# Two column groups of heads in one slot of the values' output, in a two-layer conditioned transformer

## The edit

The output of the product with the values holds two column groups in each slot of 32 partitions, on 20 of them. The stationary of a head has 20 columns: for the even group the values and the ones stand in the first ten and zeros in the last ten, for the odd group the other way round, and the two matmuls of a slot accumulate into one output. So the output has 256 columns for each batch row instead of 512; ScalarE copies 256, and two transposes instead of four bring it back. The number of matmuls with the values stays. ScalarE copies the values from PSUM in two instructions, one for each parity. GpSimd clears v_aug at the start and writes the ones, which VectorE did before. The projection's bias row moves to the second half, and the host lays the columns of the values' weight and the rows of the projection's weight out in the new order. All four order strings are new.

```diff
--- before.py
+++ after.py
@@ -27,6 +27,9 @@
 MROW = PARTS
 MSK = 16384.0
 HALVES = 4
+
+
+VROW = HD + 1
 
 
 
@@ -53,21 +56,21 @@
 ORDER = {
-    "POOL": ("xx001210213200030311201012022004111222431135532236453336337677555444559944888669677667aa77b88ba8"
...
+    "POOL": ("x0011021233000021301011011104422122513452320332533326637647447555488599686697776a9a979498ab8b889"
...
@@ -163,20 +166,20 @@
         rstd = each("rstd", [128, 2], F32)
         h_cat = each("h_cat", [128, 2, CAT], F16)
         hT = each("hT", [MAIN, 3, TOK], F16)
-        v_aug = each("v_aug", [128, 2, H, HD + 1], F32)
+        v_aug = each("v_aug", [128, 2, 2, H // 2, 2 * VROW], F32)
         qk_cat = each("qk_cat", [128, 2, 2 * H, SLOT], F16)
         qkT = each("qkT", [128, 2, 2 * NG, 128], F16)
         mx = each("mx", [128, 2, NJ, NG], F32)
         probs = each("probs", [128, 2, NJ, NG, 128], F32)
         rden = each("rden", [128, 2, H], F32)
-        o_nat = each("o_nat", [128, 2, 2, HALF + 1], F32)
+        o_nat = each("o_nat", [128, 2, D + 1], F32)
         onT = each("onT", [HALF + 1, 2, 2, 128], F32)
         ff_rest = each("ff_rest", [128, TOK], F32)
         ps = [ctx.enter_context(nc.psum_tensor(f"ps{s}", [128, 2, 512], F32)) for s in range(STREAMS)]
 
         def o_rows(s, b):
 
-            return qkT[s][:, b, :, :].rearrange("p c t -> p (c t)").bitcast(F32)
+            return qkT[s][:, b, 0:NG, :].rearrange("p c t -> p (c t)").bitcast(F32)
 
         def ff_rows(s, m, n):
 
@@ -186,7 +189,8 @@
             return unit[:, (m % 2) * TOK:(m % 2 + n) * TOK]
 
         def heads_of(s, b):
-            return ps[s][:, b, :].rearrange("p (h e) -> p h e", h=H)
+            slots = ps[s][:, b, 0:256].rearrange("p (a e) -> p a e", a=2 * NJ)
+            return slots[:, :, 0:2 * VROW].rearrange("p a (i e) -> p a i e", i=2)
 
         const_in, sel_in, c_in = sem("const_in"), sem("sel_in"), sem("c_in")
         x_in = [sem(f"x_in{n}") for n in range(3)]
@@ -275,8 +279,11 @@
                                         channel_multiplier=1).then_inc(ident_ok, 1)
                 for s in range(STREAMS):
                     nc.gpsimd.memset(qk_cat[s][:, :, :, PARTS:SLOT], 0.0).then_inc(fill_ok, 1)
-                pool.wait_ge(fill_ok, STREAMS)
+                    nc.gpsimd.memset(v_aug[s][:, :, :, :, :], 0.0).then_inc(fill_ok, 1)
+                pool.wait_ge(fill_ok, 2 * STREAMS)
                 for s in range(STREAMS):
+                    for i in range(2):
+                        nc.gpsimd.memset(v_aug[s][:, :, i, :, i * VROW + HD], 1.0).then_inc(fill_ok, 1)
                     nc.gpsimd.memset(qk_cat[s][:, :, H:2 * H, MROW], MSK).then_inc(fill_ok, 1)
                 yield
 
@@ -394,9 +401,10 @@
                 h_rows(H_ATT)
                 yield
                 act.wait_ge(qkv_ps[s], at(n, 2, 2))
-                nc.scalar.activation(v_aug[s][:, :, :, 0:HD],
-                                     ps[s][:, :, 2 * D:3 * D].rearrange("p b (h d) -> p b h d", h=H),
-                                     ACT.Copy, scale=1.0 / WS)
+                for i in range(2):
+                    nc.scalar.activation(v_aug[s][:, :, i, :, i * VROW:i * VROW + HD],
+                                         ps[s][:, :, 2 * D + i * HALF:2 * D + (i + 1) * HALF].rearrange(
+                                             "p b (a d) -> p b a d", d=HD), ACT.Copy, scale=1.0 / WS)
                 nc.scalar.copy(qk_cat[s][:, :, :, 0:HD],
                                ps[s][:, :, 0:2 * D].rearrange("p b (h d) -> p b h d", d=HD)).then_inc(qk_hi[s], 1)
                 yield
@@ -417,7 +425,7 @@
                     yield
                 for b in range(2):
                     act.wait_ge(av_ps[s], at(n, 2, b + 1))
-                    nc.scalar.copy(o_rows(s, b), ps[s][:, b, :]).then_inc(oT_sb[s], 1)
+                    nc.scalar.copy(o_rows(s, b), ps[s][:, b, 0:256]).then_inc(oT_sb[s], 1)
                     yield
                 for b in range(2):
                     act.wait_ge(onT_ps[s], at(n, 2, b + 1))
@@ -447,8 +455,7 @@
                 nc.vector.memset(sc_sb[:, :, :], 1.0).then_inc(ones_ok, 1)
                 for s in range(STREAMS):
                     nc.vector.memset(h_cat[s][:, :, 0:3 * EDGE].rearrange("p b (e c) -> p b e c", e=3)[:, :, :, 0:PAD], 1.0).then_inc(ones_ok, 1)
-                    nc.vector.memset(v_aug[s][:, :, :, HD], 1.0).then_inc(ones_ok, 1)
-                    nc.vector.memset(o_nat[s][:, :, :, HALF], 1.0).then_inc(ones_ok, 1)
+                    nc.vector.memset(o_nat[s][:, :, D], 1.0).then_inc(ones_ok, 1)
                     nc.vector.memset(ff_rest[s][64:128, :], 1.0).then_inc(ones_ok, 1)
                 dve.wait_ge(sel_in, 16)
                 nc.vector.tensor_copy(sel[:, :], selc[:, :]).then_inc(sel_ok, 1)
@@ -585,13 +592,13 @@
                 for b in range(2):
                     dve.wait_ge(on_ps[s], at(n, 2, b + 1))
                     heads = heads_of(s, b)
-                    nc.vector.reciprocal(out=rden[s][:, b, :], in_=heads[:, :, HD]).then_inc(on_ok[s], 1)
+                    nc.vector.reciprocal(out=rden[s][:, b, :].rearrange("p (a i) -> p a i", i=2),
+                                         in_=heads[:, :, :, HD]).then_inc(on_ok[s], 1)
                     dve.wait_ge(on_ok[s], at(n, 4, 2 * b + 1))
                     nc.vector.tensor_tensor(
-                        o_nat[s][:, b, :, 0:HALF].rearrange("p c (h d) -> p c h d", d=HD),
-                        heads[:, :, 0:HD].rearrange("p (c h) d -> p c h d", c=2),
-                        rden[s][:, b, :].rearrange("p (c h) -> p c h", c=2).unsqueeze(3).broadcast_to([128, 2, H // 2, HD]),
-                        ALU.mult).then_inc(on_ok[s], 1)
+                        o_nat[s][:, b, 0:D].rearrange("p (a i d) -> p a i d", i=2, d=HD), heads[:, :, :, 0:HD],
+                        rden[s][:, b, :].rearrange("p (a i) -> p a i", i=2).unsqueeze(3).broadcast_to(
+                            [128, 2 * NJ, 2, HD]), ALU.mult).then_inc(on_ok[s], 1)
                     yield
                 gated(0)
                 yield
@@ -627,8 +634,8 @@
                 yield
                 pe.wait_ge(sel_ok, 1)
                 pe.wait_ge(consts_ok, 2)
-                pe.wait_ge(ones_ok, 1 + 4 * STREAMS)
-                pe.wait_ge(fill_ok, 2 * STREAMS)
+                pe.wait_ge(ones_ok, 1 + 3 * STREAMS)
+                pe.wait_ge(fill_ok, 5 * STREAMS)
                 yield
                 ada(0, 1)
                 yield
@@ -735,31 +742,33 @@
                     if layer == 0:
                         pe.wait_ge(cut_ok[s], at(n // 2, HALVES, 2 * b + 2))
                     for g in range(NG):
+                        a, i = g // 2, g % 2
                         for j in range(NJ):
-                            last = nc.tensor.matmul(ps[s][SLOT * j:SLOT * j + HD + 1, b, g * 128:(g + 1) * 128],
-                                                    v_aug[s][:, b, NJ * g + j, :], probs[s][:, b, j, g, :],
-                                                    start=True, stop=True, skip_group_check=True)
+                            last = nc.tensor.matmul(ps[s][SLOT * j:SLOT * j + 2 * VROW, b, a * 128:(a + 1) * 128],
+                                                    v_aug[s][:, b, i, NJ * a + j, :], probs[s][:, b, j, g, :],
+                                                    start=(i == 0), stop=(i == 1), skip_group_check=True)
                     last.then_inc(av_ps[s], 1)
                     yield
                 for b in range(2):
                     pe.wait_ge(oT_sb[s], at(n, 2, b + 1))
-                    for g in range(NG):
-                        last = nc.tensor.transpose(ps[s][:, b, g * 128:(g + 1) * 128],
-                                                   o_rows(s, b)[:, g * 128:(g + 1) * 128], ident[:, :])
+                    for a in range(2):
+                        last = nc.tensor.transpose(ps[s][:, b, a * 128:(a + 1) * 128],
+                                                   o_rows(s, b)[:, a * 128:(a + 1) * 128], ident[:, :])
                     last.then_inc(on_ps[s], 1)
                     yield
                 for b in range(2):
                     pe.wait_ge(on_ok[s], at(n, 4, 2 * b + 2))
                     for c in range(2):
-                        last = nc.tensor.transpose(ps[s][0:HALF + 1, b, c * 128:(c + 1) * 128],
-                                                   o_nat[s][:, b, c, :], ident[:, :])
+                        rows = HALF + c
+                        last = nc.tensor.transpose(ps[s][0:rows, b, c * 128:(c + 1) * 128],
+                                                   o_nat[s][:, b, c * HALF:c * HALF + rows], ident[:, :])
                     last.then_inc(onT_ps[s], 1)
                     yield
                 pe.wait_ge(wp_in[layer], 32)
                 for b in range(2):
                     pe.wait_ge(onT_sb[s], at(n, 2, b + 1))
                     for c in range(2):
```

(33 more changed lines are left out.)

## The computation

```python
mod = silu(c) @ Wa + ba                       # shift, scale, gate for both halves of a layer
h = norm(x) * (1 + sc_msa) + sh_msa           # layer norm, modulated
q, k, v = heads(h @ Wq), heads(h @ Wk), heads(h @ Wv)      # 16 heads of 9
w = softmax(q @ k.T / 3 (+ causal mask in layer 0))
o = concat(w @ v)                              # 128 x 144 for each batch row
x = x + g_msa * (o @ Wp + bp)
h = norm(x) * (1 + sc_mlp) + sh_mlp
x = x + g_mlp * (act(h @ W1 + b1) @ W2 + b2)   # silu in layer 0, gelu in layer 1; 576 hidden
```

## Baseline

| | us |
|---|---|
| time, median of 3 (363.24 to 364.28) | 363.65 |
| the profiled execution's own time | 360.66 |
| its span | 358.9 |
| TensorE (PE) busy | 315.2 (88%) |
| TensorE weight load (PEld) busy | 222.7 (62%) |
| VectorE (DVE) busy | 246.6 (69%) |
| ScalarE (ACT) busy | 214.1 (60%) |
| GpSimd (POOL) busy | 127.6 (36%) |

### Profiler output for the unedited kernel

How to read it: one execution, slowest core, us unless ns; L and a number is a source line. 1 busy time by engine, 2 the same in 40 slices (tenths; PEclk the granted TensorE clock), 3 DMA queues, 4 the chain that set the end, 5 groups by cost and what they waited for, 6 DMA issues and landing times.

```text
span 358.9 us, 9311 instructions
## 1 busy us (share of the span) xinstructions
PE 315.2 (88%) x3840; PEld 222.7 (62%) x3856; DVE 246.6 (69%) x646; ACT 214.1 (60%) x341; POOL 127.6 (36%) x242
## 2 busy tenths in 40 slices
PE   3894968997999698999999889999699999889995
PEld 0332536675777376677777647577466778667874
DVE  3769796728745975888675976787647587876540
ACT  3354356861696357769874447543956856687711
POOL 5211143815363222222342255523744234202240
PEclk9999699999899588999999989999879999999998
DMA  6922000000000000000100000000000000000001
GB/s 176 267 64 59 0 2 3 3 2 2 1 2 2 0 2 2 3 2 2 36 2 2 17 18 2 2 2 1 3 2 2 2 3 2 17 4 2 2 0 51
DMA packets 6818, 6.84 MB, mean 19 GB/s; under 512 B 648, under 2 KB 6072, under 8 KB 6776
## 3 DMA queue, kind: packets, MB, share of 16 engines
q1 hardware_dynamic: 6776, 6.24, 6.5%
HBM read 5.06 MB, written 1.18 MB: 17 GB/s over the span
## 4 chain that ended last, share of the span: by engine, by line
PE 63%; DVE 17%; ACT 9%; issue 5%; POOL 3%; DMA 1%; POOLq 0%; SPq 0%; DVEq 0%
PE ps L781 10%; PE ps L792 10%; PE ps L739 8%; DVE mx L572 7%; PE ps L675 6%; PE ps L763 4%; ACT probs L414 3%; PE ps L747 3%; PE ps L684 3%; PE ps L703 3%; PE ps L621 3%; PE ps L650 3%; PE ps L727 3%; PE ps L698 2%; PE ps L712 2%
## 5 line engine op out<-in xcount | busy, mean ns | idle before, releaser
L572 DVE TENSOR_REDUCE mx<-ps 128x8 f32<-128x1024 f32 x64 | 77.3, 1214 | 17.4 <-PE ps L703 17.2
L414 ACT ACTIVATE probs<-ps 128x1024 f32<-128x1024 f32 x64 | 65.7, 1033 | 16.1 <-PE ps L727 15.8
L302 POOL TENSOR_TENSOR x_all<-x_all,ln 128x288 f32<-128x288 f32 x32 | 25.3, 792 | 63.5 <-DVE ln L547 63.2
L319 POOL TENSOR_SCALAR_AFFINE_SELECT probs<-probs 128x1024 f32<-128x1024 f32 x32 | 34.8, 1092 | 29.0 <-ACT probs L414 28.6
L781 PE MATMUL ps<-hT,w 112*128 112x256 f16 (+1 forms) x320 | 43.6, 286 | 1.4 <-DVE hT L540 1.2
L296 POOL TENSOR_TENSOR h_cat<-ln,h_cat 128x64 f16<-128x64 f32 x32 | 16.3, 510 | 69.4 <-DVE h_cat L532 69.4
L792 PE MATMUL ps<-w_sb,probs 128*128 128x144 f32 x256 | 38.1, 292 | 0.1
L781 PEld LDWEIGHTS ps<-hT,w 112*128 112x128 f16 (+1 forms) x320 | 30.9, 103 | 10.5 <-issue 3.5
L547 DVE TENSOR_TENSOR ln<-ps,gate 128x288 f32<-128x288 f32 x32 | 14.5, 454 | 31.9 <-PE ps L792 21.4
L792 PEld LDWEIGHTS ps<-w_sb,probs 128*128 128x128 f32 x256 | 33.4, 189 | 3.0 <-ACT probs L435 1.4
L675 PE MATMUL ps<-w,hT 112*128 112x432 f16 (+1 forms) x128 | 29.7, 375 | 4.8 <-DVE hT L540 4.6
(11 more groups left out here) (80 smaller groups left out, 609.1 us busy)
## 6 DMA issues: line engine op xcount, KB each, us to landing
out_dram<-x_all SPq DMA_DIRECT2D x8, 144.0 KB, 2.0
wa_sb<-w_ada_dram SPq DMA_DIRECT2D x4, 270.0 KB, 6.4
w_sb<-w_fc_dram SPq DMA_DIRECT2D x2, 360.0 KB, 8.2
x_all<-x_dram SPq DMA_DIRECT2D x1, 576.0 KB, 9.8
raw_main<-w_main_dram SPq DMA_DIRECT2D x2, 252.0 KB, 4.8
raw_edge<-w_edge_dram SPq DMA_DIRECT2D x2, 252.0 KB, 5.6
x_all<-x_dram SPq DMA_DIRECT2D x1, 432.0 KB, 5.4
raw_main<-w_main_dram SPq DMA_DIRECT2D x2, 189.0 KB, 5.1
```

The lines of the kernel that those rows point to most:

```text
L302: nc.gpsimd.tensor_tensor(x_all[:, r0:r0 + 2, :], x_all[:, r0:r0 + 2, :], ln[s][:, :, :], ALU.add).then_inc(x_ok[s], 1)
L319: nc.gpsimd.affine_select(out=p, in_=p, compare_op=ALU.is_ge, fill=0.0, base=0, pattern=[[0, 2 * NG], [1, 128]], channel_multiplier=-1).th ...
L414: nc.scalar.activation(probs[s][:, b, j0:j0 + 2, :, :].rearrange("p j g q -> p (j g q)"), ps[s][:, :, :].rearrange("p i k -> p (i k)"), AC ...
L572: nc.vector.tensor_reduce(mx[s][:, b, j0:j0 + 2, :].rearrange("p j g -> p (j g)"), ps[s][:, :, :].rearrange("p i (g k) -> p (i g) k", g=NG ...
```

## Expected

TensorE was taken to bound the kernel, busy 270.0 of 300 us; minus 7.0 to 9.2 us of its work, about 2 us taken off for idle time, new orders zero net: about minus 6.5 us, 357 us, range 352 to 362.5.

## Timing with the edit

Change in run time: -5.3%.

| | before | after |
|---|---|---|
| time, median us | 363.44 | 341.06 (340.04 to 343.49) |
| span of the profiled execution | 358.9 | 339.7 |
| PE busy | 315.2 | 307.5 |
| DVE busy | 246.6 | 252.3 |
| ACT busy | 214.1 | 211.2 |

The ratio is 0.9473, with a 95% interval of 0.9429 to 0.9517. The change is faster by about 19 us by the ratio, the cautious figure, and by 22 us by the medians; 6.5 us had been forecast. Ratios leave out the executions in a slower state (over 1.5% above the quickest of the same kernel), medians hold them.

A forecast was written before the change was run, and what follows sets the result against it.

The forecast's parts named there:

- zero net with a spread of 3 us: All four engines' order strings: the new orders were expected to change the time by zero net, spread some 3 us.
- Less TensorE work counts one for one: Middle stretch, 30 to 330 us, four streams interleaved: work taken off TensorE shortens the time nearly one for one.
- the 64 transposes that fall away: TensorE, bringing the values' output back: 64 of 128 transposes go, saving 7.0 us at full pace to 9.2 us busy.
- The sum of the forecast: Whole kernel: TensorE minus 7.0 to 9.2 us, about 2 us taken off, orders zero: about minus 6.5 us, 357 us.
- The allowance of 2 us for idle time that grows as work gets thinner: TensorE: about 2 us taken off the saving, for idle time that grows when its work shrinks.
- Stationaries of 20 columns at the old pace: TensorE's value matmuls: still 1024, 29 ns each, pace expected unchanged with 20 columns for 10.
- The rival, a load that costs by its columns in the open: Value matmuls: 8.6 ns more per load, 8.8 us over 1024, eats the saving; near 366 us; chance of slower 0.07.
- The output's copy: ScalarE: halves from 512 to 256 columns, 32 times 0.215, minus 6.9 us; counts only where TensorE sits idle.
- the values' copy: ScalarE: becomes two copies of 144 columns, about 290 ns each, so plus 16 times 0.17, 2.7 us.

## Looking back

### Why the prediction was wrong in size

The forecast said 357 us, faster, from less TensorE work; the kernel took 341.06 us. The direction was right, the main cause was not.

**The main cause is the new orders of the steps.** The forecast set them at zero net with a spread of 3 us. That step failed. With the old layout and only the new order strings the kernel took 346.3 us, ratio 0.9625 to before, about 13.5 us; with the new layout and the old strings the ratio was 1.0008, nothing. The instructions of before were thus worth 4% by their sequence alone. The profile had room for it, and the forecast read past it: TensorE was busy 270.0 of 300 us in the middle, so 30 us of idle time stood there, and 43.7 in the whole span of 358.9 (some 39, an estimate, with the matmuls counted in that the trace lacks). The forecast subtracted from the busy time and let the idle time only grow, by 2 us. With the new orders on the old layout it was 28.9 us.

**How the orders do it**, as the stretches show it; no run took this part by itself. At the start they put off four VectorE instructions that prepare weights, 2.7 us of work from 30.9 us on, which the old orders ran ahead of a copy that TensorE waited 3.0 us for: from 18 to 36 us TensorE is busy 17.2 us for 12.8. From 72 to 108 us they keep VectorE at work (32.0 us busy, against 19.5; 7.2 us of the difference are row maxima), and from 108 to 144 us, where TensorE waited for row maxima and normed rows under the old orders, it is busy 34.3 for 30.6 us.

**The granted clock** is higher with them, 0.975 for 0.949. In before it fell to its lower level (1.2 of 2.4 GHz) at five places behind waits of 0.9 to 3.0 us, and at one, from 117.6 to 127.8 us, ahead of the waits of 1.3 and 1.8 us there, with TensorE busy 3.06 us from 114.0 to 117.5. Matmuls run at half pace in such stretches: 64 with the values took 3.62 us at the lower clock and 1.87 at the full one, in the changed kernel. The executions of the kernel before give a rough price: three granted 0.944 took 361.6 us and one granted 0.966 took 357.6, 4 us for 0.022, though those at 0.949 to 0.955 scatter from 360.5 to 364.3. By that, an estimate, the 0.026 of the orders are worth 4 to 5 us of the 13.5. At most they are worth some 10 us of full-speed time: 0.051 of a span of 358.9 us is 18.3 us, and 0.025 of 344.8 us is 8.6. The rest is idle time proper. No run held the clock and changed the waits alone, so this split is argued, not shown.

**The gain lies in the first half of the work, and a join of two orders costs 7 us or more.** New orders up to 155 us with the old ones behind gave 0.9774, the opposite 1.0338, new orders up to 60 us only 1.0253. By an estimate from the traces the second half of TensorE's work takes 164 to 166 us in all of these, as it does under either whole set, and the first half 173 us under the new orders, 187 under the old, and 180, 198 and 194 in the three joined ones. So the new orders' second half is no quicker than the old one, and a join is paid for soon behind it. Which engine's string and which single steps matter stays open: all four strings were always changed together.

**Less TensorE work counts one for one: true only with orders that fit.** The forecast put the 64 transposes that fall away at 7.0 to 9.2 us. The group's busy time fell by 5.7 us (18.4 to 12.7), and by 6.8 with the same orders (19.5 with the transposes done twice). In time they were worth about 4.3 us under the new orders: doing them twice moved the ratio from 0.9473 to 0.9592. The whole layout was worth 0.9473 against 0.9625, about 5.5 us. Under the old orders it was worth nothing (ratio 1.0008): TensorE idled 43.2 us, and its clock was lower on average (0.939 for 0.952 in the executions compared). The sum of the forecast would have failed without the new orders too, the other way. The allowance of 2 us for idle time that grows as work gets thinner was too small for the old orders, and for the new ones about right: 7.0 to 9.2 less 2 is 5.0 to 7.2, against 5.5.

**Stationaries of 20 columns at the old pace: right.** 34.3 us busy for 1024 matmuls, against 34.1 with 10 columns under the same orders. The rival, a load that costs by its columns in the open, named 8.6 ns a load. The load itself did get longer by about that much, its median from 92 to 100 ns, but it lies under the matmuls. The Trainium skill, TensorE: Matmul & The Clock Gate, section LDWEIGHTS (loading the stationary operand), gives columns divided by 1.2 as the nanoseconds of a load, by which ten more columns are 8.3 ns, an estimate. The trace agrees in this difference, and not in the whole: 20 columns would be 16.7 ns, and it has 100.

**ScalarE: right in size, and off the path.** The output's copy fell from 586 to 373 ns (0.215 us saved was forecast, 0.213 measured), the values' copy takes 2 x 299 for 411 ns (290 each was forecast). ScalarE's busy time fell by 2.9 us with two table loads more. The change with the transposes doubled keeps ScalarE's saving (211.5 us busy, against 216.8 with the old layout under the same orders) and took 345.5 us for 346.3, so the saving brought next to nothing in time.

### What to carry to other kernels

Where several streams share engines that work in a fixed sequence, that sequence is a cost of its own: with the same instructions, new sequences were worth 13.5 us of 361 here. Before a change is priced by the work that it removes, read how much the engine that bounds it idles, and in which stretches the others are thinly used just ahead, since that is what new orders can win. Look for one-off work that stands before a copy on which the bounding engine waits. Take away work and keep an order made for the old durations, and the saving can turn into waiting, as it did here; price layout and orders apart by running each alone. Don't judge a sequence by running it up to some point with another behind it: the two joins at about 155 us cost some 18 us together, more than the 13.5 us that were looked for.

### What the runs showed of the hardware

TensorE's lower clock came at or behind waits of one to three us at five of the six places where it fell in before. The first is a wait of 3.03 us for the turned rows that ends at 35.84 us, and the four projection matmuls behind it take 1.62 us where four ahead of it took 0.91:

```profile
31.90 0.91 PE L675 MATMUL ps<-w,hT 112*128 112x432 f16 x4
35.84 1.62 PE L675 MATMUL ps<-w,hT 112*128 112x432 f16 x4 [3.03 <-DVE hT L540]
```

The sixth shows that no such wait is needed. The granted clock was 1.00 up to 117.5 us and 0.50 from 117.7 on, with idle gaps of at most 0.20 us since 112 us, and the two long waits there began only afterwards.

Nor is the clock the same in every execution of one program: 0.944 to 0.966 for the kernel before, with 4 us between them. The changed kernel went from 0.970 to 0.979 and from 343.5 to 340.0 us in four executions, the new layout with the old orders from 0.920 to 0.952 and from 366.4 to 358.3 us in ten. What makes one spread more than the other was not tried.
